# Starting xg's product with W3 ahead of the first pair of V, with the loads and the rounding reordered to match

### Which function is being tuned?

```python
h = jnp.maximum(_layernorm(x, axis=-1), 0.0)                 # x: 4096 x 256
support = jnp.concatenate((adj @ h, adj, xg), axis=1)        # adj: 4096 x 4096, xg: 4096 x 256
x = x + support @ weight + bias                              # weight: (256 + 4096 + 256) x 256
```

### Which lines change?

On TensorE, the eight high products of xg's first half go ahead of the transposes of the first pair, and the rest of xg's chunk is laid between the first transposes and projections; the two gap products go. The chunks of the first two pairs of V are now multiplied whole, all high products and then all low ones, with the next transposes between the two and the next projection behind. The loads, the rounding on ScalarE and the subtractions on VectorE follow that order; the first chunk of adj is rounded in two halves, and the statistics of x are taken three pairs ahead in place of four.

```diff
@@ sync (queue of loads)
+            sp.dma_start(w3raw, w3).then_inc(w3_loaded, 16)
             load_x(0)
-            sp.dma_start(w3raw, w3).then_inc(w3_loaded, 16)
+            sp.dma_start(w1raw, w1).then_inc(w1_loaded, 16)
             load_x(1)
             load_w2(0)
-            sp.dma_start(raw[:, 0, 2:4], xg[0, :, 2:4]).then_inc(raw_loaded[0], 16)
             load_chunk(1)
@@ scalar
-            act.dma_start(w1raw, w1).then_inc(w1_loaded, 16)
-            act.dma_start(raw[:, 0, 0:2], xg[0, :, 0:2]).then_inc(xg_half_loaded, 16)
+            act.dma_start(raw[:, 0, 0:1], xg[0, :, 0:1]).then_inc(xg0_loaded, 16)
+            act.dma_start(raw[:, 0, 1:2], xg[0, :, 1:2]).then_inc(xg1_loaded, 16)
+            act.dma_start(raw[:, 0, 2:4], xg[0, :, 2:4]).then_inc(raw_loaded[0], 16)
...
+            def a_high_first():
+
+                raw_in(act, 1)
+                for b in (slice(A11, A21 + 1, 2), slice(A22, A12 + 1, 2)):
+                    nc.scalar.activation(high_of(1)[:, b], raw_of(1)[:, b], ACT.Copy).then_inc(aH_ready, 1)
...
+            act.wait_ge(w3_loaded, 16)
+            nc.scalar.activation(V[:, :, PAIRS, 0, :], w3raw, ACT.Copy).then_inc(w3H_ready, 1)
+            xg_high(xg0_loaded, slice(0, 1), xg0H_ready)
+            xg_high(xg1_loaded, slice(1, 2), aH_ready)
             act.wait_ge(w1_loaded, 16)
             nc.scalar.activation(w1H[:], w1raw, ACT.Copy).then_inc(w1H_ready, 1)
             deviation(0)
+            xg_high(raw_loaded[0], slice(2, 4), aH_ready)
             h_high_first()
-            act.wait_ge(w3_loaded, 16)
-            nc.scalar.activation(V[:, :, PAIRS, 0, :], w3raw, ACT.Copy).then_inc(w3H_ready, 1)
-            xg_high(0)
-            xg_high(1)
             deviation(1)
+            h_high(1)
             v_high(0)
-            h_high(1)
-            a_high(1)
+            a_high_first()
             deviation(2)
             h_high(2)
             v_high(1)
-            deviation(3)
             for t in range(PAIRS):
...
-                if t + 4 < PAIRS:
-                    deviation(t + 4)
+                if t + 3 < PAIRS:
+                    deviation(t + 3)
@@ vector
+            dve.wait_ge(w3H_ready, 1)
+            nc.vector.tensor_tensor(V[:, :, PAIRS, 1, :], w3raw, V[:, :, PAIRS, 0, :].bitcast(f32), ALU.subtract)\
+                .then_inc(w3L_ready, 1)
+            xg_low(xg0H_ready, 1, slice(0, 1), xg0L_ready)
             centre_first()
+            xg_low(aH_ready, 1, slice(1, 2), aL_ready)
             dve.wait_ge(w1H_ready, 1)
             nc.vector.tensor_tensor(w1L[:], w1raw, w1H[:].bitcast(f32), ALU.subtract).then_inc(w1L_ready, 1)
             h_low_first()
+            xg_low(aH_ready, 2, slice(2, 4), aL_ready)
             invert(0)
-            dve.wait_ge(w3H_ready, 1)
-            nc.vector.tensor_tensor(V[:, :, PAIRS, 1, :], w3raw, V[:, :, PAIRS, 0, :].bitcast(f32), ALU.subtract)\
-                .then_inc(w3L_ready, 1)
             moments(1)
             centre(1)
-            xg_low(0)
             v_full(0)
-            xg_low(1)
             invert(1)
+            h_low(1)
             v_low(0)
-            h_low(1)
             moments(2)
             centre(2)
             a_low(1)
             h_low(2)
+            invert(2)
             v_full(1)
-            invert(2)
             moments(3)
             v_low(1)
             centre(3)
-            invert(3)
             for t in range(PAIRS):
-                if t + 4 < PAIRS:
-                    moments(t + 4)
-                if 1 < t + 1 < PAIRS:
-                    if t > 1 and t + 2 < PAIRS:
-                        h_low(t + 2)
+                if t and t + 3 < PAIRS:
+                    moments(t + 3)
+                if t and t + 2 < PAIRS:
+                    h_low(t + 2)
+                if t and t + 1 < PAIRS:
                     v_low(t + 1)
-                if t + 4 < PAIRS:
-                    centre(t + 4)
+                if t and t + 3 < PAIRS:
+                    centre(t + 3)
                 if t < PAIRS - 1:
                     a_low(t + 2)
-                if t == 0:
-                    h_low(3)
...
-                if t + 4 < PAIRS:
-                    invert(t + 4)
+                if t + 3 < PAIRS:
+                    invert(t + 3)
@@ tensor
+            def all_high(c):
+
+                g = first_group(c)
+                for kh in range(2):
+                    pe.wait_ge(aH_ready, 2 * g + 1 + kh if c == 1 else 2 * g + 2)
+                    for rows in range(2):
+                        for nh in range(2):
+                            high_terms(rows * 2 + nh, of_v(c, kh, nh), g, block_of(c, kh, rows))
+
+            def all_low(c):
+                g = first_group(c)
+                pe.wait_ge(aL_ready, 2 * g + 2)
+                for kh in range(2):
+                    for rows in range(2):
+                        for nh in range(2):
+                            last = low_term(rows * 2 + nh, of_v(c, kh, nh), g, block_of(c, kh, rows))
+                last.then_inc(summed, 4)
...
+            xg_first_high()
             transpose_first()
-
-            for _ in range(WARM_GAP):
-                nc.tensor.matmul(vP[1][:, 0, 0:P], ident[:], ident[:], start=True, stop=True)
+            xg_first_low()
+            xg_second_high()
             project(0)
-
-            for _ in range(WARM_GAP):
-                nc.tensor.matmul(vP[1][:, 0, 0:P], ident[:], ident[:], start=True, stop=True)
-            pe.wait_ge(w3L_ready, 1)
-            sum_half(0, 0)
+            xg_second_low()
             transpose(1)
-            sum_half(0, 1)
             project(1)
             for t in range(PAIRS):
+                if t < 2:
+
+                    pe.wait_ge(vL_ready, t + 1)
+                    all_high(t + 1)
+                    transpose(t + 2)
+                    all_low(t + 1)
+                    project(t + 2)
+                    continue
                 if t + 2 < PAIRS:
                     transpose(t + 2)
```

More of the change, by code:

```diff
@@ L16 @@
 WARMUP = 8
-WARM_GAP = 1
 A22, A11, A12, A21 = range(4)
@@ L143, in build @@
         bn00_ready, mv00_ready, xc00_ready = sem("bn00_ready"), sem("mv00_ready"), sem("xc00_ready")
-        hT00_ready, hH00_ready, hL00_ready, xg0H_ready = sem("hT00_ready"), sem("hH00_ready"), sem("hL00_ready"), sem("xg0H_ready")
+        hT00_ready, hH00_ready, hL00_ready = sem("hT00_ready"), sem("hH00_ready"), sem("hL00_ready")
+        xg0_loaded, xg1_loaded, xg0H_ready, xg0L_ready = sem("xg0_loaded"), sem("xg1_loaded"), sem("xg0H_ready"), sem("xg0L_ready")
         plain_done = sem("plain_done")
-        xg_half_loaded, res_loaded = sem("xg_half_loaded"), sem("res_loaded")
+        res_loaded = sem("res_loaded")
         ident_zero, ident_ready, warmed = sem("ident_zero"), sem("ident_ready"), sem("warmed")
@@ L336, in a_high, with xg_high @@
                     nc.scalar.activation(high_of(g + 1)[:, S2:S4 + 1], S[:, S2:S4 + 1], ACT.Copy).then_inc(aH_ready, 1)
[L338 to L346, removed]
+            def xg_high(loaded, b, done):
+                act.wait_ge(loaded, 16)
+                nc.scalar.activation(aH[:, 0, b], raw[:, 0, b], ACT.Copy).then_inc(done, 1)
+            def a_high_first():
+                raw_in(act, 1)
+                for b in (slice(A11, A21 + 1, 2), slice(A22, A12 + 1, 2)):
+                    nc.scalar.activation(high_of(1)[:, b], raw_of(1)[:, b], ACT.Copy).then_inc(aH_ready, 1)
             def h_high(s):
@@ L472, in s_low, with xg_low @@
                     .then_inc(aL_ready, 2)
[L474 to L478, removed]
+            def xg_low(high, n, b, done):
+                dve.wait_ge(high, n)
+                nc.vector.tensor_tensor(aL[:, 0, b], raw[:, 0, b], aH[:, 0, b].bitcast(f32), ALU.subtract).then_inc(done, 1)
             def moments(s):
@@ L687, in sum_half @@
                 ready = 2 * g + (kh + 1 if c == 0 else 2)
-                if ready > 1:
-                    pe.wait_ge(aH_ready, ready)
+                pe.wait_ge(aH_ready, ready)
                 for rows in range(2):
-                    if ready == 1:
-                        pe.wait_ge((xg0H_ready, aH_ready)[rows], 1)
                     for nh in range(2):
@@ L706, in sum_half, with xg_first_high, xg_first_low, xg_second_high @@
                     last.then_inc(summed, 4)
+            def xg_first_high():
+                pe.wait_ge(w3H_ready, 1)
+                for rows in range(2):
+                    pe.wait_ge((xg0H_ready, aH_ready)[rows], 1)
+                    for part in range(2):
+                        if rows == 0 and part == 1:
+                            pe.wait_ge(w3L_ready, 1)
+                        for nh in range(2):
+                            nc.tensor.matmul(acc[:, rows * 2 + nh], of_v(0, 0, nh)[part], high_of(0)[:, block_of(0, 0, rows)],
+                                             start=part == 0, stop=False)
+            def xg_first_low():
+                for rows in range(2):
```

(23 more changed lines are left out.)

### What does the profiler show before the change?

The page is one execution under the profiler, slowest core; times in us unless marked ns, Lnnn a source line. Parts: engine busy times, 40 slices in busy tenths (PEclk is TensorE's granted clock), DMA queues, the critical chain, the costliest instruction groups (busy, mean ns, idle before and its releaser), DMA issues.

```text
span 398.0 us, 4976 instructions
## 1 busy us (share of the span) xinstructions
PE 391.4 (98%) x1833; PEld 325.2 (82%) x1833; DVE 345.2 (87%) x393; ACT 210.9 (53%) x210; POOL 69.3 (17%) x158
## 2 busy tenths in 40 slices
PE   8899999999999999999999999999999999999996
PEld 7788888888888888888888888888888888888885
DVE  4999989888758799999998679999998589999953
ACT  4546463553545657547564556646654544755700
POOL 3539452543600000000021000000030100000030
PEclk9999999999999999999999999999999999999999
DMA  7957665775635996663689984654689974465263
GB/s 255 414 203 280 226 249 198 294 260 186 226 118 171 361 270 255 259 229 146 221 313 262 281 325 156 240 210 135 283 299 279 276 314 172 147 221 213 95 102 110
DMA packets 18009, 92.08 MB, mean 231 GB/s; under 512 B 2064, under 2 KB 2320, under 8 KB 8848
## 3 DMA queue, kind: packets, MB, share of 16 engines
q1 hardware_dynamic: 15264, 80.48, 54.6%
q0 software_dynamic: 2432, 10.49, 11.6%
q10 hardware_dynamic: 288, 0.79, 0.7%
HBM read 84.41 MB, written 9.44 MB: 236 GB/s over the span
## 4 chain that ended last, share of the span: by engine, by line
PE 90%; DVE 6%; DMA 2%; issue 1%; SPq 0%; DVEq 0%
PE acc L661 28%; PE acc L660 28%; PE acc L664 28%; DMA X<-xn 2%; PE acc L805 1%; PE acc L798 1%; PE acc L799 1%; PE acc L780 1%; DVE bn L483 1%; DVE aL L465 1%; DVE vf L542 1%; DVE xc L512 1%; DVE hL L521 1%; DVE aL L477 1%; PE acc L732 0%
## 5 line engine op out<-in xcount | busy, mean ns | idle before, releaser
L660 PE MATMUL acc<-aH,V 128*128 128x512 f32 x428 | 169.0, 395 | 0.2 <-ACT aH L342 0.2
L661 PE MATMUL acc<-aH,V 128*128 128x512 f32 x428 | 167.6, 392 | 0.0
L465 DVE TENSOR_TENSOR aL<-raw,aH 128x2048 fp32r<-128x2048 f32 (+1 forms) x67 | 137.2, 2071 | 11.5 <-ACT aH L328 11.5
L328 ACT ACTIVATE aH<-raw 128x2048 fp32r<-128x2048 f32 (+1 forms) x67 | 116.6, 1742 | 34.2 <-PE acc L664 33.5
L664 PE MATMUL acc<-aL,V 128*128 128x512 f32 x428 | 122.6, 391 | 1.4 <-DVE aL L477 1.4
L664 PEld LDWEIGHTS acc<-aL,V 128*128 128x128 f32 x428 | 80.3, 188 | 19.4 <-DVE aL L477 1.8
L660 PEld LDWEIGHTS acc<-aH,V 128*128 128x128 f32 x428 | 80.4, 188 | 16.9 <-issue 0.3
L661 PEld LDWEIGHTS acc<-aH,V 128*128 128x128 f32 x428 | 80.4, 188 | 16.7
L471 DVE TENSOR_TENSOR aL<-S,aH 128x2048 fp32r<-128x2048 f32 x27 | 61.7, 2287 | 9.6 <-ACT aH L336 9.6
L334 ACT ACTIVATE aH<-S 128x1024 fp32r<-128x1024 f32 x27 | 28.7, 1063 | 65.2 <-PE acc L664 52.5
L454 DVE TENSOR_TENSOR S<-raw 128x1024 f32<-128x1024 f32 x27 | 33.1, 1225 | 2.5
(11 more groups left out here) (90 smaller groups left out, 314.2 us busy)
## 6 DMA issues: line engine op xcount, KB each, us to landing
raw<-adj SPq DMA_DIRECT2D x64, 1024.0 KB, 5.2
X<-xn SPq DMA_DIRECT2D x16, 256.0 KB, 5.4
w2s<-w SPq DMA_DIRECT2D x16, 256.0 KB, 2.7
raw<-xg SPq DMA_DIRECT2D x3, 1024.0 KB, 4.9
out<-res POOLq DMA_DIRECT2D x3, 1024.0 KB, 8.8
out<-res POOLq DMA_DIRECT2D x8, 256.0 KB, 8.6
res<-xt POOLq DMA_DIRECT2D x1, 1024.0 KB, 7.7
res<-S POOLq DMA_DIRECT2D x4, 256.0 KB, 3.8
```

Source lines behind the costliest of these rows:

```text
L328: nc.scalar.activation(high_of(g)[:, 0:blocks], raw_of(c)[:, 0:blocks], ACT.Copy).then_inc(aH_ready, 2)
L465: nc.vector.tensor_tensor(low_of(g)[:, 0:blocks], raw_of(c)[:, 0:blocks], high_of(g)[:, 0:blocks].bitcast(f32), ALU.subtract).then_inc(aL_ ...
L660: nc.tensor.matmul(acc[:, bank], weights[0], high_of(g)[:, b], start=first, stop=False)
L661: return nc.tensor.matmul(acc[:, bank], weights[1], high_of(g)[:, b], start=False, stop=False)
```

### What were the times without the change?

| what | value |
|---|---|
| time, median of 3 runs | 399.66 us (399.32 to 400.31) |
| the profiled execution: its time, its span | 399.8 us, 398.0 us |
| PE busy | 391.4 us (98%), 1833 matmuls |
| DVE busy | 345.2 us (87%) |
| ACT busy | 210.9 us (53%) |
| granted clock of TensorE | full (1.00) in every stretch |
| starts of two 128x512 products in a row | 10.24 and 10.47 us, 0.23 us apart |
| PE, 0 to 10 us / 10 to 15 us | busy 8.23 us / 3.58 us |
| PE, 15 to 35 us / 35 to 40 us | busy 20.00 us / 4.82 us |

### What was expected?

TensorE was taken as the bound, busy 391.4 of 398.0 us. A best-case gain of nearly 3 us was almost all given back by loads and a new wait; half a microsecond off gave 399.1 us, between 397.6 and 400.7.

### Did it help?

Change in run time: +1.4%.

The changed kernel takes 404.77 us (median of 6, 404.01 to 407.27) against 399.69 us of the kernel before (median of 6, 398.79 to 400.73): ratio 1.0135, 95% interval 1.0115 to 1.0156. It is slower by about 5 us. The profiled execution is the slowest of the six (407.27 us), so a second profile of the same kernel stands among the experiments.

The account below looks back on a forecast made before the run.

Parts of the forecast that it names:

- TensorE bounds the kernel, and the profile has little idle time there: Whole kernel: TensorE busy 391.4 of 398.0 us, so a changed start wins only idle time, at best nearly 3 us.
- The landings: First loads, in their new queue places: x estimated at 5.9 us, W1 about 7.7, xg's second half about 8.8.
- The slower case that I named: Start: xg's second half lands at 10.35 us, not 8.8; everything behind moves 1.5 us, time about 401; slower given 0.19.
- Eight times 0.23 us: Start: eight products of xg with W3, 0.23 us each, fill TensorE's wait for data ahead of the first transposes.
- The start's end: First projection ends near 13.2 us, against 8.4 before, and the second near 16.7.
- The new wait: Second chunk: third transposes behind sixteen products delay its rounding to about 25.3 us, after TensorE is done near 24.1.

Follow-up runs that it names:

- run 398: Not a run's label: 'one run' is contiguous memory, 398 GB/s the load rate; changed kernel with xg's first pieces read so: 403.15 us.

### Why was the prediction wrong?

The prediction was 399.1 us, within 397.6 to 400.7, most likely no change; the changed kernel took 404.77 us, against 399.69 us.

The main cause of the loss is in the loop: the transposes of the next pair of V stand behind sixteen products. With the changed loop on the old start the kernel took 402.94 us, and with only those transposes moved ahead of the products 399.89 us, 3.05 us less (3.34 less by what each takes over the kernel before beside it) and level with the kernel before (ratio 1.0004, 0.9992 to 1.0015). The second cause is in the start: the first loads of xg come slowly. With them read from memory where each piece lies in one run, and nothing else changed, the changed kernel took 403.15 us against 405.27 us, 2.12 us less (2.41 by what each takes over the kernel before beside it).

The traces show both prices in the changed kernel itself. Between the end of the second projection and the seventh pair's transposes each of these kernels does the same work; the times are us on PE's timeline:

| kernel | second projection ends | seventh transposes start | between |
|---|---|---|---|
| before | 17.96 | 47.94 | 29.98 |
| changed loop on the old start | 16.95 | 50.20 | 33.25 |
| changed kernel, second profile | 19.63 | 52.87 | 33.24 |
| changed kernel, xg's pieces in one run each | 17.47 | 50.71 | 33.24 |
| changed loop on the old start, transposes ahead | 17.82 | 48.02 | 30.20 |

So the loop with the transposes behind the products costs about 3.3 us, on the old start as on the new. The changed start ends the second projection 1.67 us late in this profile of the changed kernel, 2.94 us in the other, and not late with xg's pieces in one run.

- **"TensorE bounds the kernel, and the profile has little idle time there": right, and the reason why there was little to win.** What it left out is that VectorE was nearly as full in that stage: busy 14.61 of 15 us from 15 to 30 us before, with 10.73 us in the changed kernel. Time that VectorE loses there can come back as waits of TensorE.
- **The landings: this step failed first.** I put x at 5.9, W1 at 7.7 and xg's second half at 8.8 us, and gave no time for W3 and xg's first pieces, as if the first loads of a queue came when they came before. ScalarE could begin on W3 only at 6.25 and 5.91 us in two profiles of the changed kernel, and on W1 at 10.15 and 9.66 us. The loads moved at 108 to 128 GB/s from 3.6 to 4.8 us, against 379 GB/s before; with xg's pieces in one run each it was 398 GB/s, and ScalarE began on W3 at 4.47 us. I had priced a load by its place in the queue and not by what it reads. That the load on one queue slowed W3 on the other fits what the Trainium skill says in "DMA: Bandwidth & Descriptors", section "Issuing engines are not separate DMA queues": loads from all engines run on the same 16 DMA engines and interleave. The trace agrees: from 3.6 to 4.8 us W3's queue moved 0.04 to 0.07 MB and xg's 0.08 to 0.09, against 0.23 and 0.25 MB with xg's pieces in one run.
- **The slower case that I named, about 401 us, came in and was priced too low.** It had xg's second half landing at 10.35 us; 8.7 and 8.2 us from its issue at 1.66, it landed near 10.4 and 9.9. The late W3 and the price of the loop were not in it.
- **"Eight times 0.23 us": the products ran at about half pace.** TensorE was idle for 2.03 to 2.23 us between the warm-up and W3's first product, and the eight products then took 3.34 to 3.75 us. In one of the two profiles the granted clock fell to 0.81 from 7.2 to 9 us and to 0.61 from 9 to 12.5 us, with 0.50, the 1.2 GHz level, from 8.7 to 11.0 us; in the other the clock's record stays at 1.00 while single products last 628 ns in place of 389. The prediction took the full clock for granted and counted the dropped gap products as pure gain. From W3's first product to the second transposes TensorE's rows list no wait in either profile, so W3's landing and the slow products set most of the start; W1 and xg's second half stand close behind. With thirteen warm-up products in place of eight the idle stretch vanished, xg's second half started at 11.47 us instead of 12.38, after a wait of 0.39 us for its rounding, and the kernel took 404.29 us against 405.27 and 404.77 in two measurements of the changed kernel: 0.5 to 1 us, not clear of their scatter. The pace is no third cause beside the two, since with xg's pieces in one run the idle stretch shrinks to 0.67 us and the products take 2.09 us. The Trainium skill, "TensorE: Matmul & The Clock Gate", section "What's actually happening", has the throttled state as the default, which activity releases; the trace agrees, with the warm-up's own 128x128 products at 421 ns and later transposes of that shape at 272.
- **The start's end: mis-sized.** I put the first projection's end at 13.2 us and the second's at 16.7. The first ended at 16.93 and 15.63 us in the two profiles. The second ended at 20.90 us in one and at 19.63 us in the other, against 17.96 before: 1.7 to 2.9 us late, where I had it 1.3 us early.
- **The new wait: right in place and near in size, wrong in price.** I foretold that the second chunk would wait for its rounding, because the third transposes stand behind sixteen products, and put it at 1.2 us; it is 1.54 us. But I had it only give back a gain. I followed ScalarE's rounding, and not VectorE, which waits for the same transposes: in the changed loop on the old start it idled 3.10 us ahead of the low part of h, and TensorE waited later too, 0.88 us for the low part of the fifth pair's h. The whole price is 3.05 us by the times and 3.3 us in the traces. Moving the transposes takes it away; how much of it goes through VectorE was not measured apart.
- **The statistics three pairs ahead, the chunk whole and the rounding in halves** cost nothing that shows on the old start: all three are in the kernel that took 399.89 us.
- **What stays open.** With the changed start and the old loop the kernel took 404.49 us, hardly less than the changed kernel: there the transposes stand early, but TensorE waits 1.30 us for VectorE to centre the third pair, and the stretch to the seventh transposes takes about 32 us, 2 more than before. So on this late start the old loop loses time too, and moving the transposes ahead may only trade one wait for another; that was not run. The new start with xg in one run each and the transposes ahead was not run together either, so whether beginning with W3 wins anything then is not known. Nor is it settled what makes the pieces slow: the run gave them arrays of their own, which changes the row pitch and the place in memory at once.

### What carries over to other kernels?

When a transpose or any other short step feeds a chain through two other engines, place it by the chain's length and not by what TensorE has ready: ask which engine idles while it is late, and whether that engine has slack to make it up. When an order of loads is changed, price each load by what it reads as well as its place, from the rate in the window where it runs. And idle time ahead of a first product can cost more than itself, if the products behind it then run at the lower clock; filling it until the data was there brought at most 1 us here.

### What did the runs show of the hardware?

While pieces of 2 and 4 KB rows cut from rows of 8 KB were loading, the two queues together moved 101 to 128 GB/s from 3.6 to 4.8 us in four profiles, and with the same pieces from memory in one run 398 GB/s, in as many packets. The DMA engines' busy share was 0.63 to 0.69 and 1.19: the slow stretch is not a full one. The Trainium skill, "DMA: Bandwidth & Descriptors", section "Latency and other measured facts", has copies between HBM tensors slow down at row pitches that are large powers of two, from 207 GB/s at 512 KiB to 103 at 4 MiB; a slow stretch at 8 KB was seen here, and no run tells whether it is the same effect.

The clock can fall while TensorE works, after a short idle stretch ahead of it. In the second profile of the changed kernel TensorE was idle for 2.03 us up to 7.21 us, and the granted clock read 0.50 from 8.7 to 11.0 us; with the changed start and the old loop it was idle for 2.29 us up to 7.61 us, and the clock read 0.50 from 9.2 to 12.0 us. With five more warm-up products in the idle stretch it stayed at 1.00, and the median product of W3 took 397 ns.

The granted clock's record can stay at 1.00 over products that take 628 ns where others take 389 ns; in the second profile of the same kernel the record falls with them. In the kernel before it reads 1.00 too over warm-up products of 421 ns, a shape that takes 272 ns later. The durations are the safer sign.
